# Interaction network on eight cores: one factor of every product in PSUM, all low parts on VectorE, GpSimd only gathers, rotations of x read from DRAM

## The edit

Each step still has ten slots. `HOW` gives for each slot how it is done: p (split, product written to PSUM), v (split, product in SBUF), w (whole). VectorE makes every product, two neighbouring slots in one instruction where neither is p, and every low part. The repeated factor (x in `pz0`, h in `hrep`) lies in PSUM, put there by a ScalarE copy. GpSimd only gathers. x is written twice to a DRAM scratch tensor `x2`, and the eight rotations, `xrep` and the crossed product's factors are read from there, one DMA for four rotations. The warm-up of TensorE has 20 matmuls, before 34.

```diff
-STREAM = [("L0", 0, 0), ("L1", 0, 0), ("L0", 1, 0), ("L1", 0, 1), ("L1", 1, 0), ...]
-MAKERS = ["vWvgvWvgvW"] * 10 + ["vWvgvgvggW"] * 5 + ["vgvgvWvW"]
+STREAM = [("L0", 0, 0), ("L0", 1, 0)] + [("L1", 2 * late + j, half) for late in range(2) for half in range(2)
+                                         for j in range(2)]
+HOW = {-1: "pv", 0: "pvwwpwwvpw", **{q: "pvwwpwwvpw" for q in range(1, 9)},
+       **{q: "pvwwpwwvpw" for q in range(9, 15)}, 15: "--wwpwwvpv"}
-WARM_UP = 34
+WARM_UP = 20
-        pz0, pz1, pV = ps("pz0", [128, 2, T]), ps("pz1", [128, 2, T]), ps("pV", [128, 2, T])
-        pM = ps("pM", [128, 2, T])
+        pz0, pz1, pV = ps("pz0", [128, T]), ps("pz1", [128, 2, T]), ps("pV", [128, T])
+        hrep, pP = ps("hrep", [128, 2, T]), ps("pP", [128, 2, T])
 # sync
+            def load_early(q):
+                written(q)
+                if q >= 2:
+                    sp.wait_ge(made, slot_of(q - 2, "L1", 5).made)
+                of = bass.AP(tensor=x2.tensor, offset=2 * q * F * T, ap=[[T, F], [SHIFT_S * T, REP], [1, 4 * T]])
+                sp.dma_start(XE[:, q % 2, :, :], of).then_inc(early_loaded[q % 2], 16)
-            def load_xw(q):
-                for s in range(REP):
-                    sp.dma_start(XW[:, q % 2, s, :], XD[SHIFT_S * s:SHIFT_S * s + XW_ROWS, q % 2, :]).then_inc(xw_loaded[q % 2], 16)
 # gpsimd: no product() any more; gathers only
 # vector
-                nc.vector.tensor_tensor(P[:, ring % P_RING, :, :], pair,
-                                        other.unsqueeze(1).broadcast_to([128, 2, T]), ALU.mult).then_inc(made_v, 1)
+            def factors(x):
+                if x.kind == "L1":
+                    dve.wait_ge(hrep_ready, 2 * x.q + x.half + 1)
+                    other = hrep[:, x.half, :]
+                else:
+                    dve.wait_ge(xrep_ready, x.q + 1)
+                    other = pz0[:, :]
+                ...
+            def product(x):
+                if x.how == "p" and x.psum_free:
+                    dve.wait_ge(low_v, x.psum_free)
+                rotated, other = factors(x)
+                nc.vector.tensor_tensor(products_at(x), rotated, other.unsqueeze(1).broadcast_to([128, 2, T]),
+                                        ALU.mult).then_inc(made, 1)
+            def wide_product(x):
+                ...
+                nc.vector.tensor_tensor(P[:, x.pair % PAIR_RING, :, :], tile[:, x.q % 2, :, :],
+                                        other.unsqueeze(1).broadcast_to([128, 4, T]), ALU.mult).then_inc(made, 1)
 # scalar
+            def spread_x(q):
+                if q >= 1:
+                    act.wait_ge(z0_read, q)
+                act.wait_ge(xrep_loaded, 16 * (q + 1))
+                nc.scalar.copy(pz0[:, :], xrepS[:, :]).then_inc(xrep_ready, 1)
+            def spread_h(q, half):
+                if q >= 1:
+                    act.wait_ge(made, slot_of(q - 1, "L1", 7 + 2 * half).made)
+                act.wait_ge(h_loaded[half], 16 * (q + 1))
+                nc.scalar.copy(hrep[:, half, :], hrepS[:, half, :]).then_inc(hrep_ready, 1)
 # tensor: the low parts of a slot come two slots later than its high part (tensor_lows)
```

More of the change, by code:

```diff
@@ L78, with __init__ @@
 class Slot:
[L81 to L84, removed]
+    def __init__(self, entry, how, step, at):
+        self.kind, self.u, self.half = entry
+        self.how, self.step, self.at = how, step, at
         self.q = step + 1 if self.kind == "L0" else step
[L88 to L101, removed]
@@ L104 @@
-SLOTS = all_slots()
-STEPS = {q: [x for x in SLOTS if x.step == q] for q in range(-1, NQ)}
-BY_MAKER = {m: [x for x in SLOTS if x.maker == m] for m in "vg"}
-PARTS = [x for x in SLOTS if x.split]
[L108 to L122, removed]
@@ L126, in px_unit @@
[L126 to L141, removed]
+        self.split = how != "w"
+STEPS = {q: [Slot(STREAM[at], how, q, at) for at, how in enumerate(HOW[q]) if how != "-"] for q in range(-1, NQ)}
@@ new lines, with vector_lows @@
+SLOTS = [x for q in range(-1, NQ) for x in STEPS[q]]
+PARTS = [x for x in SLOTS if x.split]
+PAIRS = [SLOTS[n:n + 2] for n in range(0, len(SLOTS), 2)]
+STEP_PAIRS = {q: [p for p in PAIRS if p[0].step == q] for q in range(-1, NQ)}
+WHOLE = sorted({8 * x.half + 2 * x.u + t for x in SLOTS if x.kind == "L1" and not x.split for t in range(2)})
+assert all(x.at % 2 == 0 for x in SLOTS if x.how == "p") and STEPS[NQ - 1][-1].split
+def vector_lows(n):
+    before = [x for x in PAIRS[n - 1] if x.how == "v"] if n > 1 else []
+    return before + [x for x in PAIRS[n] if x.how == "p" or (n == 0 and x.how == "v")]
@@ new lines, in tensor_lows @@
+def tensor_lows(q, at):
+    step = {x.at: x for x in STEPS[q]}
+    back = {x.at: x for x in STEPS.get(q - 1, [])}
+    if q == -1:
+        behind = [step[0], step[1]] if at == 1 else []
+    elif at < 2:
+        behind = [back[8 + at]] if 8 in back else []
+    elif at == 2:
+        behind = [step[0], step[1]] if 0 in step else [back[8], back[9]]
+    elif at == 3:
+        behind = []
+    else:
+        behind = [step[at - 2]]
+    if q == NQ - 1 and at == 9:
+        behind += [step[8], step[9]]
+    return [x for x in behind if x.split]
@@ new lines, in count @@
+def count():
+    for n, x in enumerate(PARTS):
+        x.part = n + 1
+    for n, x in enumerate([x for x in SLOTS if x.how == "g"]):
+        x.low = n + 1
+    made = low_v = psum_free = 0
+    px_low = {}
+    for n, pair in enumerate(PAIRS):
+        wide = "p" not in (pair[0].how, pair[1].how)
+        for x in pair:
+            x.pair, x.wide = n, wide
+            made += not (wide and x is pair[1])
+            x.made = made
+            x.psum_free = psum_free
+        for x in vector_lows(n):
+            low_v += 1
+            x.low = low_v
+            if x.how == "p":
+                psum_free = low_v
+        q = pair[0].step
+        j = STEP_PAIRS[q].index(pair)
+        if q in PX_STEPS:
+            if q == -1 or j == PAIR_PX:
+                px_low[q] = [psum_free]
+            if q == -1 or j == PAIR_PX_LOW:
+                low_v += 1
+                psum_free = low_v
+                px_low[q] += [low_v]
+    for x in [x for x in PAIRS[-1] if x.how == "v"]:
+        low_v += 1
+        x.low = low_v
+    done = 0
+    for q in range(-1, NQ):
+        for x in STEPS[q]:
+            if not x.split:
+                done += 1
+                x.done = done
+            for y in tensor_lows(q, x.at):
+                done += 1
+                y.done = done
+    return px_low
@@ new lines, with slot_of, ends_z1, px_place @@
+PX_LOW = count()
+for _x in SLOTS:
+    assert _x.how != "p" or _x.psum_free < _x.low
+def slot_of(q, kind, at):
+    return next(x for x in SLOTS if (x.q, x.kind, x.at) == (q, kind, at))
+def ends_z1(q):
+    return max((x for x in SLOTS if (x.q, x.kind) == (q, "L1")), key=lambda x: x.done)
+def px_place(step):
+    k, c = PX_STEPS[step]
+    return slice(0, 128) if c is None else slice(F * c, F * c + F), k, k % 2
+def build(nc, table, ids, dense_ctx, w0_d, w0x_d, w1_d, w2_d, consts_d, ones_d,
@@ L192, in build @@
         W2hi, W2lo = sb("W2hi", [128, W2_TILES, 128], F32R), sb("W2lo", [128, W2_TILES, 128], F32R)
-        bias = sb("bias", [128, 3])
-        b0t, b1t, b2t = (bias[:, n:n + 1] for n in range(3))
+        W0xhi = sb("W0xhi", [128, 128], F32R)
         W2f = sb("W2f", [H, 128])
+        consts = sb("consts", [128, 6])
+        b0t, b1t, b2t, sign_t, minus_t, low_t = (consts[:, n:n + 1] for n in range(6))
         wt1, wtz = sb("wt1", [128, HID1]), sb("wtz", [128, HID1])
@@ L234, in build @@
[L234 to L240, removed]
+        w0_loaded, w1_loaded, w2_loaded, consts_loaded = (sem("w0_loaded"), sem("w1_loaded"), sem("w2_loaded"),
+                                                          sem("consts_loaded"))
@@ new lines, in build @@
+        top_loaded, w1f_loaded, w2f_loaded, ones_loaded = (sem("top_loaded"), sem("w1f_loaded"), sem("w2f_loaded"),
+                                                           sem("ones_loaded"))
+        w0_sum, w_hi, w_lo, zeroed = sem("w0_sum"), sem("w_hi"), sem("w_lo"), sem("zeroed")
+        xg_gathered = [sem(f"xg_gathered{q}") for q in range(QUAD)]
+        xq_gathered = [sem(f"xq_gathered{k}") for k in range(NK)]
+        x2_head, x2_quad = [sem(f"x2_head{q}") for q in range(QUAD)], [sem(f"x2_quad{k}") for k in range(NK)]
@@ new lines, in build @@
+        early_loaded, late_loaded = ([sem(f"{n}_loaded{r}") for r in range(2)] for n in ("early", "late"))
+        xrep_loaded, xrep_ready = sem("xrep_loaded"), sem("xrep_ready")
+        px_loaded, xqrot_loaded = [sem(f"px_loaded{c}") for c in range(QUAD)], sem("xqrot_loaded")
+        h_made, hrep_ready = sem("h_made"), sem("hrep_ready")
+        h_loaded = [sem(f"h_loaded{half}") for half in range(2)]
+        made, hi_ready, low_v, low_g, main_done = (sem("made"), sem("hi_ready"), sem("low_v"), sem("low_g"),
```

(240 more changed lines are left out.)

504 lines of the change are left out of this document (192 added, 312 removed).

## The computation

```python
e = stack([tbl_f[ids[:, f]] for f in range(32)], axis=1)       # x: (2048, 32, 32), float32
def cin(x, (W0, W1, W2), (b0, b1, b2)):
    h = x
    for i, (W, b) in enumerate(...):                           # O = 128, 128, 1
        z = relu(einsum('bhd,bmd,ohm->bod', h, x, W.reshape(O, H, F)) + b)
        h, direct = z[:, :O//2], z[:, O//2:]                   # the last layer: all direct
    return concat(directs, axis=1).sum(-1)                     # (B, 129)
h = concat([cin(e), dense_ctx], axis=1)                        # (B, 145)
y = relu(relu(h @ W_top1 + b1) @ W_top2 + b2) @ W_top3
```

## Baseline

| | before |
|---|---|
| time, three runs | 518.29 us (517.21 to 518.68) |
| span of the profiled execution (core 1, the slowest) | 520.2 us; the eight cores 503.1 to 520.2 us |
| busy: PE, DVE, ACT, POOL | 360.5, 429.2, 195.3, 353.5 us |
| 250 to 350 us: DVE, PE, POOL busy | 99.58, 76.39, 77.54 us, at a granted TensorE clock of 0.85 |
| chain that ended last | DVE 49%, issue 24%, PE 7%, DMA 6%, ACT 4% |
| first layer-1 product starts; last low part of the chain ends | 56.43 us; 481.81 us |
| DMA | 61.61 MB; the main queue 57.75 MB, 51.8% of 16 engines' span |

### Its profile

How to read it: one execution, slowest core, us unless ns; L and a number is a source line. 1 busy time by engine, 2 the same in 40 slices (tenths; PEclk the granted TensorE clock), 3 DMA queues, 4 the chain that set the end, 5 groups by cost and what they waited for, 6 DMA issues and landing times.

```text
span 520.2 us, 3734 instructions; the slowest of 8 cores (503.1 to 520.2 us)
## 1 busy us (share of the span) xinstructions
PE 360.5 (69%) x1100; PEld 227.9 (44%) x1100; DVE 429.2 (83%) x270; ACT 195.3 (38%) x252; POOL 353.5 (68%) x152
## 2 busy tenths in 40 slices
PE   0660638696777769796867788678476886976990
PEld 0540335353544445453544455355344554553660
DVE  1343399996959999999999999999999999699510
ACT  1321325243534344434443444345424352544220
POOL 4885646949497979497979497849877665647000
PEclk9975569887697979887987879789779879798966
DMA  7572666676566576468575568656564655050000
GB/s 208 112 170 63 144 140 140 146 152 139 116 143 138 140 157 141 103 149 166 142 152 131 110 130 167 147 110 135 117 140 83 147 117 120 0 105 17 0 0 0
DMA packets 37655, 61.61 MB, mean 118 GB/s; under 512 B 7058, under 2 KB 9380, under 8 KB 37508
## 3 DMA queue, kind: packets, MB, share of 16 engines
q1 hardware_dynamic: 34068, 57.75, 51.8%
q10 hardware_dynamic: 1520, 2.59, 1.8%
q0 software_dynamic: 2048, 1.05, 1.2%
HBM read 4.84 MB, written 0.00 MB: 9 GB/s over the span
## 4 chain that ended last, share of the span: by engine, by line
DVE 49%; issue 24%; PE 7%; DMA 6%; ACT 4%; another core or an unknown queue 3%; SPq 3%; POOL 1%; DVEq 0%; ACTq 0%; POOLq 0%
DVE Plo L474 24%; DVE P L463 18%; DVE h L513 3%; SPq L326 2%; DMA xrot_late<-XW 2%; ACT Phi L611 2%; PE pz L753 1%; DVE PX L492 1%; PE pz L758 1%; DVE feat L520 1%; DMA XG<-in_table,ids_t 1%; DMA hrep<-hT_rows 1%; POOL Pg L430 1%; DMA XQ<-XD 1%
## 5 line engine op out<-in xcount | busy, mean ns | idle before, releaser
L430 POOL TENSOR_TENSOR Pg<-xrot_early,hrep 128x1024 f32<-128x1024 f32 x47 | 153.8, 3286 | 87.5 <-DMA hrep<-hT_rows 67.2
L611 ACT CAST Phi<-P 128x1024 fp32r<-128x1024 f32 x76 | 79.6, 1049 | 190.1 <-DVE P L463 176.2
L474 DVE TENSOR_TENSOR Plo<-P,Phi 128x1024 fp32r<-128x1024 f32 x76 | 142.2, 1873 | 10.2 <-ACT Phi L611 10.2
L430 POOL TENSOR_TENSOR Pg<-xrot_late,hrep 128x1024 f32<-128x1024 f32 x37 | 103.2, 2793 | 19.2 <-PE pz L758 11.5
L753 PE MATMUL pz<-Plo,W1hi 128*128 128x512 f32 x172 | 64.6, 460 | 71.4 <-DVE Plo L474 71.4
L758 PE MATMUL pz<-Pg,W1f 128*128 128x512 f32 x168 | 107.6, 776 | 7.3 <-POOL Pg L430 7.3
L474 DVE TENSOR_TENSOR Plo<-Pg,Phi 128x1024 fp32r<-128x1024 f32 x42 | 88.8, 2114 | 11.5 <-ACT Phi L611 11.4
L420 POOL DMA_INDIRECT XQ<-in_table,ids_t x48 | 78.1, 1627 | 8.8 <-issue 6.3
L749 PE MATMUL pz<-Phi,W1lo 128*128 128x512 f32 x172 | 80.0, 465 | 0.0
L753 PEld LDWEIGHTS pz<-Plo,W1hi 128*128 128x128 f32 x172 | 33.5, 213 | 91.5 <-DVE Plo L474 86.2
L750 PE MATMUL pz<-Phi,W1hi 128*128 128x512 f32 x172 | 72.0, 419 | 0.0
(11 more groups left out here) (78 smaller groups left out, 306.5 us busy)
## 6 DMA issues: line engine op xcount, KB each, us to landing
xrot_early<-XW SPq DMA_DIRECT2D x64, 256.0 KB
xrot_late<-XW SPq DMA_DIRECT2D x64, 256.0 KB, 5.2
hrep<-hT_rows SPq DMA_DIRECT2D x32, 256.0 KB, 4.2
XW<-XD SPq DMA_DIRECT2D x64, 104.0 KB
xrep<-XD SPq DMA_DIRECT2D x16, 256.0 KB
XD<-XQ SPq DMA_DIRECT2D x24, 64.0 KB, 2.7
Pg<-in_w ACTq DMA_DIRECT2D x1, 1024.0 KB, 7.8
XQrot<-XW SPq DMA_DIRECT2D x4, 256.0 KB
```

The costliest lines, as they stand in the source:

```text
L430: nc.gpsimd.tensor_tensor(Pg[:, ring % PG_RING, :, :], pair, hrep[:, x.q % 2, x.half, :].unsqueeze(1).broadcast_to([128, 2, T]), ALU.mult) ...
L474: nc.vector.tensor_tensor(Plo[:, r, :, :], whole, Phi[:, r, :, :].bitcast(F32), ALU.subtract).then_inc(lo_ready, 1)
L611: nc.scalar.copy(Phi[:, (x.part - 1) % PART_RING, :, :], whole).then_inc(hi_ready, 1)
```

## Timing with the edit

| | before | after |
|---|---|---|
| time | 518.14 us, median of 5 (514.47 to 518.68) | 441.46 us, median of 5 (439.69 to 452.80) |
| span of the profiled execution | 520.2 us (core 1) | 437.9 us (core 5) |
| busy: PE, DVE, ACT, POOL | 360.5, 429.2, 195.3, 353.5 us | 318.6, 318.3, 178.5, 64.3 us |
| first layer-1 product starts; last low part ends | 56.43 us; 481.81 us | 49.06 us; 416.26 us (core 5) |

What follows compares the result with a forecast made beforehand. VectorE was taken to bound the sixteen steps, with TensorE nearly even after the change. Head 42 us, steps 331 us and tail 33 us summed to 406 us, with a range of 382 to 442 us.

Steps and rivals of the forecast that it cites:

- VectorE bounds the steps and runs at the price it has where GpSimd makes no products: Sixteen steps: VectorE's 128x1024 subtractions go from 2.13 to 1.23 us, products from 2.06 to 1.18, its step to 20 us.
- A step is 21 us, since TensorE at a granted clock of 0.85 needs 20.5 us: Each step: VectorE at 20 us and TensorE at about 20.5 us are nearly even, so 21 us, from 26.6 before.
- 331 forecast: The stretch of steps: fifteen full ones at 21 us and a last one of eight slots make 331 us.
- Layer 1 begins at 42 us, as the copies that `hT` waited behind are gone: Head: without ScalarE's copies of later chunks, layer 1 starts at about 42 us, through DRAM, in place of 56.4 us.
- The tail stays near 33 us: After the last low part: the remaining work takes near 33 us, against 38 us before.
- TensorE at half the clock throughout, near 620 us: Rival for the steps: 35 us each, sixteen 550 us, the whole near 620 us; a slower kernel was given 0.03.

## Afterwards

### Why the steps came as forecast and the head did not

The main cause of the gain: VectorE, which bounds the steps, gives up sharing its SBUF reads with GpSimd's products. Between 250 and 350 us its 128x1024 instructions fall from 2.0 us in the mean (1.45 to 2.46 us by group, 46 of them) to 1.22 us, and a step from 26.6 to about 20.8 us, though VectorE now makes all ten products in place of five. In the kernel with its gathers spread (409.0 us), putting GpSimd products back (two SBUF inputs, result unused, five in a step) raised exactly the VectorE instructions with both inputs in SBUF, the 128x1024 ones from 1.22 to 2.00 us, left those with one input in PSUM at 1.22 us, and cost 26 us (434.9 us). The Trainium skill, "SBUF — State Buffer", section "Who interferes with whom", states this rule: a VectorE instruction with two SBUF inputs contends with a GpSimd one that reads SBUF; one with at most one SBUF input, outside the two-port modes, does not contend. Here the trace agrees (2.00 us against 1.22 us). So both halves of the change work to one end. Without GpSimd's products the factor in PSUM is not needed for speed: the subtractions with both inputs in SBUF take 1.22 us too. With them it protects the products (1.22 us beside a busy GpSimd; with both inputs in SBUF they took 1.73 to 2.46 us in the kernel before), but not the subtractions whose inputs both lie in SBUF. With GpSimd busy again 80 of the 106 us from 515.2 to 409.0 us stay; how much of them is due to the factors in PSUM no run tells, as none puts them alone back into SBUF.

The main cause of the missing 35 us: a stall in the head, on four of the eight cores. The changed kernel issues all 64 gathers back to back from about 6 to 86 us. On core 5, the slowest, ScalarE stood still from 55.6 to 92.4 us with its data ready, VectorE and TensorE behind it, and went on 6 us after the last gather was issued. With the last 32 gathers spread over steps 1 to 8 the kernel took 413.0 us; with all but the first 16 spread, 409.0 us, and no core stalled; with 32 gathers added, 486.1 us, and ScalarE stood up to 70 us. The forecast of 406 us is the kernel with its gathers spread, within 1%, and that it is so close is in part luck: on that kernel's slowest core the head was 1 us longer than forecast, the steps 10 us longer and the tail 11 us shorter (43.2 + 340.5 + 22.1 = 405.9 us).

Step by step:

- "VectorE bounds the steps and runs at the price it has where GpSimd makes no products": right. 1.22 to 1.23 us for the 1.18 and 1.23 us taken from the head, 2.28 us for the wide product (four tiles in one instruction) put at 2.3 us.
- "A step is 21 us, since TensorE at a granted clock of 0.85 needs 20.5 us": the size is right (from the second to the last `hT_rows`, ScalarE's output of layer 0, on core 5: 92.44 to 383.7 us, 14 steps, 20.8 us each), the reason was not. The clock was higher, 0.95 and 1.00 in the two stretches from 150 to 350 us of core 5. In its place VectorE waited for the DMA of four rotations from DRAM, 31.8 us over the kernel, as the next step's layer 0 needs it and it is issued only after the DMAs that spread `hT` over the partitions. The two errors nearly cancelled: from the first layer-1 product to the last low part, cores 0 to 3, which did not stall, took 333.9 to 340.7 us, for 331 forecast. Core 5 took 367.2 us (416.26 - 49.06), so that the long stall cost it some 26 to 33 us.
- "Layer 1 begins at 42 us, as the copies that `hT` waited behind are gone": this failed, and it is the step that the forecast missed on. In the kernel before, ScalarE's copies ended at 34.3 us and TensorE's last matmul for `hT_rows` at 38.3 us, but on core 1, its slowest, ScalarE ran `hT_rows` only at 49.99 us, 3 us after GpSimd's first 29 gathers; the profile names no releaser, and the semaphore's update is recorded at 49.91 us. It was the same kind of stall, some 12 us, and was read as an order of work. Only cores 0, 1 and 3 had it; the other five, with the same copies, ran `hT_rows` at 37.3 to 38.4 us, as ScalarE's row of core 7 in the kernel before shows:

```profile
37.31 0.68 ACT L634 ACTIVATE hT_rows<-pz,bias 64x512 f32<-64x512 f32 x1 [4.45 <-PE pz L770]
```

  The change took the copies away and made the stream, and with it the stall, longer: on core 5 layer 1 began at 49.06 us and stopped again for 36.9 us. On the six cores without the first stall it began at 41.6 to 43.7 us, as forecast. The forecast had no term for a stall.
- "The tail stays near 33 us": this term was too large, 21.6 us on core 5. Between the last low part and ScalarE's `z2m` (the output of layer 2) TensorE had 17.7 us of matmuls left in the kernel before (core 1, 481.85 to 499.58 us) and has 7.3 us now (416.26 to 423.51 us).
- "TensorE at half the clock throughout, near 620 us": did not come.

In sum for core 5: 49.1 us to layer 1, 367.2 us of steps with the long stall among them and 21.6 us of tail make 437.9 us, against 42 + 331 + 33 = 406 us.

How the stream stops the other engines is shown in part: the updates of semaphores come late. On core 0 of the changed kernel the updates by which TensorE tells that a slot is done are all recorded within 0.02 us of their matmul's end (47 of them up to 145 us). On core 5 seven such matmuls ended between 53.4 and 61.7 us, and their updates are recorded at 74.9, 80.8, 86.6 and, four at once, 98.3 to 98.5 us. A wait for code has nothing in the trace for it: on core 5 the DMA queues that load instructions moved nothing from 45 to 104 us. All that moved there were the main queue and that of the gathers (packets, MB, share of 16 engines):

```profile
q1 hardware_dynamic: 1068, 4.21, 23.1%
q0 software_dynamic: 1125, 0.58, 10.4%
```

ScalarE, VectorE (15 to 18 us at a product) and TensorE were each hit; on core 4 TensorE issued matmuls one in 1.4 to 2.8 us while it lasted.

What stays open: why the updates are late, and why one group of four cores has it and the other has not. The traces of the cores that stall also hold fewer updates by DMAs than the others' for the same transfers (1640 on core 5, 2964 on core 0), so the recording of the trace may itself have a part in it; no run here tells.

### What to carry to other kernels

GpSimd computing from SBUF made the VectorE instructions with two SBUF inputs cost 1.6 to 2.1 times as much here (1.22 to 2.00 us, 0.69 to 1.46 us): count that before giving GpSimd work, or put one input of VectorE's in PSUM. When products that paced an engine's stream of gathers are taken away, pace the gathers by something else, to when their rows are needed. A long wait whose releaser the profile doesn't see is a term of its own in a forecast: look at what else runs until it ends, on all cores, before giving it a cause, and hold the time of the semaphore's update, where the trace keeps it, against the end of the instruction that makes it.

### What the runs showed of the hardware

- An unbroken stream of indirect gathers from GpSimd (one in 1.2 us, each 128 rows of 128 bytes) can stop ScalarE, VectorE and TensorE although their data is ready, as the semaphores' updates are recorded up to 37 us late. TensorE's timeline of core 4 in the changed kernel, in the last of the stream:

```profile
82.07 0.59 PE L761 MATMUL pz<-Plo,W1hi 128*128 128x512 f32 x1 [2.23 <-issue]
83.50 0.59 PE L744 MATMUL pz<-Phi,W0lo 128*128 128x512 f32 x1 [0.84 <-issue]
85.60 0.59 PE L745 MATMUL pz<-Phi,W0hi 128*128 128x512 f32 x1 [1.51 <-issue]
88.40 0.59 PE L744 MATMUL pz<-Phi,W0lo 128*128 128x512 f32 x1 [2.21 <-issue]
91.20 0.59 PE L745 MATMUL pz<-Phi,W0hi 128*128 128x512 f32 x1 [2.21 <-issue]
```

- The DMAs are not what is full then: on core 5 they were busy 14% of 50 to 93 us and moved 14 GB/s.
- The stall sits on cores 4 to 7 in all five executions of the changed kernel (422.3 to 451.0 us, against 391.8 to 410.5 us) and on cores 0 to 3 in all three of the kernel with 32 gathers more (473.1 to 490.1 us, against 398.3 to 409.1 us). In the kernel before, and with the last 32 gathers spread, a short one was on cores 0, 1 and 3 of the profiled execution.
- The clock granted to TensorE was higher where its gaps were smaller: 0.85 before with 76 us busy of 100, and 1.00 on core 5 after with 86 us busy of 100 (250 to 350 us).
